# Routed FFN tiles on one core: gate and up with the weights as the stationary operand, fetched per tile by ScalarE's queue

## The chip, the core and the metric

The kernel runs on 1 core of one Trainium2 chip. The metric is the device time of one launch in microseconds (us): the median of the runs shown. The profile is of one further execution.

## What is computed

The first half of the program (an alignment by dynamic time warping between `ctx_1024` and the normed `x`, 8 batches of 100 by 361 positions) is not touched by the change. Its result is added to `x`, normed, and goes through an attention-like product and a second norm; then comes the part in question, a feed-forward layer with 8 experts, of which each of the 800 tokens uses 2:

```python
t = _layer_norm(h, ln2_g, ln2_b).reshape(-1, H)          # 800 tokens, H = 256
logits = jnp.einsum('th,eh->te', t, gate_w)
top_vals, top_idx = jax.lax.top_k(logits, TOP_K)         # TOP_K = 2 of 8
...
for e in range(NUM_EXPERTS):
    g = jnp.einsum('th,ih->ti', t, gate_proj[e])         # 1024 inner columns
    u = jnp.einsum('th,ih->ti', t, up_proj[e])
    oe = jnp.einsum('ti,hi->th', jax.nn.silu(g) * u, down_proj[e])
    out = out + comb[:, e:e + 1] * oe
```

All of it is in float32.

## The kernel before

The program is written by hand, engine by engine, with semaphores; no scheduler moves anything. The 1600 pairs of token and expert are sorted by expert into tiles of 128 slots, each tile of one expert. At most NT = 20 tiles can be needed; 16 are in use with these inputs, and the rest are skipped by branches. DVE works out, late in the program, a `table` with the expert of each tile and the place of that expert's weights, and `ends_i`, the number of tiles (`used`).

Weights lie in a ring of RING = 3 places, each with gate, up and down of one expert (3 MB in all, 8 KB in a row of a partition). SP's queue loads experts 0 to 2 early, during the alignment, and each later expert (`load_expert`) once the tiles of the expert three places before are done.

A tile t is handled in two halves q of 512 inner columns; n = 2t + q numbers the halves. The pieces on TensorE (PE), with their lines:

- `turn_in` (L1296): two transposes of the tile's 128 token rows, which POOL has gathered from memory by `fetch_rows` (L464). `inputs` on DVE (L1046) applies gain and shift and writes `tT`.
- `gate_up(n, q)` (L1307): four matmuls, gate and up by two chunks of the 256 inputs. `tT` is stationary (128 columns), the weights move (512 columns). Out come tokens by inner columns, in banks q and 2+q.
- ScalarE (ACT) takes Silu of gate (L649), DVE multiplies it by up into `hid` (L1054).
- `turn_hidden(n, q)` (L1323): four transposes of `hid` to bank 4+q, since the next product needs inner columns on the partitions; ACT copies them into `hidT` (L655).
- `down(n, q)` (L1333): four matmuls with `hidT` stationary and 256 columns of the down weights moving, added up over both halves in bank 6. DVE scales the tile's output by the routing weight (`scale`, L1060) and POOL adds it to the output in memory (`add_rows`, L482).

Every one of these float32 matmuls stands in the trace as two records, each with a weight load (PEld) of its own; a transpose is one record. In the steady loop PE's order per tile is: second gate_up of tile t, turn_in of t+1, turn_hidden and down, first gate_up of t+1, turn_hidden, down. Before the first tile PE waits for the slots (`s_index`), for both tables (`s_table` at 2), reads `used`, keeps itself busy with two matmuls (`keep_awake`, L1169), and only then turns the first rows.

Of the kernel before, what the change touches and what calls it, by code (L numbers as in the profile page):

```python
# [10 lines left out]
I32 = mybir.dt.int32  # L11
# [34 lines left out]
RING = 3  # L46
# [6 lines left out]
EW = 3 * HC * F  # L53


def align_and_route(nc, x, ctx_t, ctx_n, ln, attn_t, gate_t, gate_proj, up_proj, down_proj, out):
    with ExitStack() as stack:
# [11 lines left out]
        weights = sb("weights", [128, RING, EW])  # L69
# [85 lines left out]
        wrap = sb("wrap", [128, 2, NT])  # L155
        tile_w = sb("tile_w", [128, NT])
        table = sb("table", [1, 2, NT], I32)
# [17 lines left out]
        hid = flat[:, 1024:2048].rearrange("p (q f) -> p q f", q=2)  # L175
        row_in = flat[:, 2048:2560].rearrange("p (q h) -> p q h", q=2)
# [13 lines left out]
        wflat = weights[:, :, :].rearrange("p r n -> p (r n)")  # L190
# [38 lines left out]
        s_w = [sem(f"expert_loaded{i}") for i in range(RING)]  # L229
# [47 lines left out]
        s_sig = sem("gate_weights")  # L277
        s_gu = sem("gate_up_ready")
        s_silu = sem("silu_ready")
        s_hid = sem("hidden_ready")  # L280
        s_ht = sem("hidden_turned")
        s_htc = sem("hidden_copied")
# [50 lines left out]

        @block.sync
        def _(sp):
# [30 lines left out]
            def load_expert(e):  # L366
                r = weights[:, e % RING, :]
                n = HC * F
                sp.dma_start(r[:, 0:n], gate_proj[e]).then_inc(s_w[e % RING], 16)
                sp.dma_start(r[:, n:2 * n], up_proj[e]).then_inc(s_w[e % RING], 16)  # L370
                sp.dma_start(r[:, 2 * n:3 * n], down_proj[e]).then_inc(s_w[e % RING], 16)

            for e in range(RING):
                load_expert(e)

            for e in range(RING):
                sp.wait_ge(s_w[e], 48)
                sp.sem_inc(s_ready, 1)
# [7 lines left out]
            for e in range(RING, NE):  # L386
                last_tile = sp.value_load(ends_i[0:1, e - RING:e - RING + 1], min_val=0, max_val=NT)
                sp.wait_ge(s_down, last_tile * 2 + 1)
                load_expert(e)
                sp.wait_ge(s_w[e % RING], 48 * (e // RING + 1))  # L390
                sp.sem_inc(s_ready, 1)
# [109 lines left out]
        def _(act):  # L501
# [143 lines left out]
            def silu(n, q):  # L645
                act.wait_ge(s_gu, n + 1)
                if not isinstance(n, int) or n >= 2:
                    act.wait_ge(s_hid, n - 1)
                nc.scalar.activation(act_g[:, q, :], bank[q][:, :], ACT.Silu).then_inc(s_silu, 1)  # L649

            def copy_hidden(n, q):
                act.wait_ge(s_ht, n + 1)
                if not isinstance(n, int) or n >= 2:
                    act.wait_ge(s_down, n)
                nc.scalar.activation(hidT[:, q, :, :], bank[4 + q][:, :].rearrange("p (f j) -> p f j", f=4),  # L655
                                     ACT.Copy).then_inc(s_htc, 1)
# [4 lines left out]
            def tile(t, p):  # L661
                with act.If(t < used):
                    silu(2 * t + 1, 1)
                    copy_hidden(2 * t, 0)
                    with act.If(t + 1 < used):
                        silu(2 * t + 2, 0)
                    copy_hidden(2 * t + 1, 1)

            silu(0, 0)
            silu(1, 1)  # L670
            copy_hidden(0, 0)
            silu(2, 0)
            copy_hidden(1, 1)
# [3 lines left out]
            with act.If(used > NT - 1):  # L677
                silu(2 * NT - 1, 1)
                copy_hidden(2 * NT - 2, 0)
                copy_hidden(2 * NT - 1, 1)  # L680

        @block.vector
        def _(dve):
# [342 lines left out]
            nc.vector.tensor_scalar(wrap[:, 0, :], tile_e[:, :], float(RING), -float(RING), ALU.is_ge, ALU.mult)  # L1026
            link(nc.vector.tensor_scalar(wrap[:, 1, :], tile_e[:, :], float(2 * RING), -float(RING), ALU.is_ge, ALU.mult))
            link(nc.vector.tensor_tensor(wrap[:, 0, :], wrap[:, 0, :], wrap[:, 1, :], ALU.add))
            link(nc.vector.tensor_tensor(tile_w[:, :], wrap[:, 0, :], tile_e[:, :], ALU.add))
            nc.vector.tensor_scalar(table[:, 1, :], tile_w[0:1, :], float(EW), None, ALU.mult)  # L1030
            nc.vector.tensor_copy(table[:, 0, :], tile_e[0:1, :])
# [32 lines left out]
            inputs(0, 0)  # L1064
            hidden(0, 0)
            inputs(1, 1)
            hidden(1, 1)
            hidden(2, 0)

            def whole_tile(t, p):  # L1070
                inputs(t + 1, 1 - p)
                hidden(2 * t + 1, 1)
                scale(t - 1, 1 - p)
                hidden(2 * t + 2, 0)

            def tile(t, p):
                with dve.If(t < used):
                    with dve.If(t + 1 < used):
                        inputs(t + 1, 1 - p)
                    hidden(2 * t + 1, 1)  # L1080
                    scale(t - 1, 1 - p)
                    with dve.If(t + 1 < used):
                        hidden(2 * t + 2, 0)
# [4 lines left out]

# [5 lines left out]
            with dve.If(used > NT - 1):  # L1094
                hidden(2 * NT - 1, 1)
                scale(NT - 2, 0)
# [6 lines left out]
        def _(pe):  # L1103
# [176 lines left out]
            pe.wait_ge(s_table, 2)  # L1280
# [6 lines left out]
            def place_of(t):  # L1287
                return pe.value_load(table[0:1, 1, bass.ds(t, 1)], min_val=0, max_val=(RING - 1) * EW)
# [12 lines left out]
            def gate_up(n, q, p, at):  # L1301
                if not isinstance(n, int) or n >= 2:
                    pe.wait_ge(s_hid, n - 1)
                for k in range(2):
                    for c in range(HC):
                        nc_o = (k * HC + c) * F + q * 512
                        last = nc.tensor.matmul(bank[2 * k + q][:, :], tT[:, p, c, :], wflat[:, bass.ds(at + nc_o, 512)],  # L1307
                                                start=(c == 0), stop=(c == HC - 1))
                last.then_inc(s_gu, 1)

            def first_half(t, p):

                e, at = expert(t), place_of(t)
                pe.wait_ge(s_ready, e + 1)
                pe.wait_ge(s_in, t + 1)
                gate_up(2 * t, 0, p, at)

            def turn_hidden(n, q):
                pe.wait_ge(s_hid, n + 1)
                if not isinstance(n, int) or n >= 2:  # L1320
                    pe.wait_ge(s_htc, n - 1)
                for f in range(4):
                    last = nc.tensor.transpose(bank[4 + q][:, f * ST:(f + 1) * ST], hid[:, q, f * 128:(f + 1) * 128],  # L1323
                                               ident[:, :])
                last.then_inc(s_ht, 1)

            def down(n, q, t, p, at):
                pe.wait_ge(s_htc, n + 1)
                if q == 0 and (not isinstance(t, int) or t >= 1):
                    pe.wait_ge(s_o, t)  # L1330
                for f in range(4):
                    o = 2 * HC * F + (4 * q + f) * H
# [84 lines left out]
```

## Time and profile before

| | before |
|---|---|
| median of 3 runs (lowest to highest) | 380.67 us (380.23 to 381.64) |
| the profiled execution: its time, its span | 381.17 us, 379.4 us |
| PE busy | 290.2 us, 76% of the span |
| ACT, DVE, POOL busy | 117.7, 171.4, 55.5 us |
| moved by DMA | 41.52 MB |
| stretch of the tiles, first gate_up to last down | 185.3 to 371.6 us |

The span is divided into 40 slices of 9.5 us on the profile's page; the tiles take the slices from the 20th on. A row of the timeline gives a start, a length and a count; as matmuls are pipelined, the length of a merged row runs over the start of the next one, so the cost of a group on PE is the distance from its start to the next group's start. The chain of waits gives these distances directly.

### The profile page before, as it was taken

What the parts mean: (1) busy time and instruction counts of PE and PEld (TensorE: products, weight loads), DVE (VectorE), ACT (ScalarE), POOL (GpSimd) and SP (SyncE); (2) the same over time, 40 slices, a digit from 0 to 9 for tenths busy, and PEclk for the clock granted to TensorE, in tenths of its full rate; (3) what the DMA queues carried; (4) which work ended last, traced back from release to release, by engine and by line L of the source; (5) the groups of instructions that cost most, each with busy time, mean ns of one, the idle gap of its engine ahead of it and who ended that gap; (6) DMA issues with size and microseconds to landing.
All of it is one profiled execution on the core that took longest, in us unless ns stands there. A gap on an engine that the chain in (4) does not pass through costs nothing.

```text
span 379.4 us, 5298 instructions
## 1 busy us (share of the span) xinstructions
PE 290.2 (76%) x1228; PEld 194.8 (51%) x1229; DVE 171.4 (45%) x847; ACT 117.7 (31%) x408; POOL 55.5 (15%) x74
## 2 busy tenths in 40 slices
PE   4994666610028987835799999999999999999991
PEld 1773644510026674634446656656656656656661
DVE  3573888989996768349122212212212212212210
ACT  1473122238775237630122212212212212212210
POOL 8000000000000002202102112221212221211111
PEclk9798699965558899655799999999999999999998
DMA  8912989991000000050100117762816401192102
GB/s 197 214 47 82 123 266 268 421 407 64 1 1 3 0 0 1 2 167 13 36 14 14 17 28 256 262 219 39 332 28 246 141 16 26 14 320 54 14 2 27
DMA packets 21521, 41.52 MB, mean 109 GB/s; under 512 B 9353, under 2 KB 16873, under 8 KB 17969
## 3 DMA queue, kind: packets, MB, share of 16 engines
q1 hardware_dynamic: 14370, 36.01, 28.6%
q0 software_dynamic: 3072, 4.20, 6.8%
q10 hardware_dynamic: 4060, 1.10, 1.9%
q8 instruction: 7, 0.11, 0.1%
q14 instruction: 12, 0.10, 0.1%
HBM read 36.38 MB, written 4.91 MB: 109 GB/s over the span
## 4 chain that ended last, share of the span: by engine, by line
PE 39%; DVE 23%; issue 19%; DMA 10%; ACT 4%; POOL 3%; POOLq 0%; SPq 0%; ACTq 0%; DVEq 0%
PE bank L1307 15%; DMA out<-big,target 7%; PE bank L1333 6%; DVE cost L800 5%; PE bank L1169 5%; DVE reach L858 4%; PE bank L1208 3%; DVE cost L795 2%; POOL out L482 2%; PE bank L1133 2%; DVE shared L796 2%; DVE below L840 2%; PE bank L1323 2%; DVE reach L837 2%; ACT xT L611 1%
## 5 line engine op out<-in xcount | busy, mean ns | idle before, releaser
L1307 PE MATMUL bank<-weights,big 128*128 x256 | 116.7, 600 | 1.6 <-DVE big L1046 1.0
L1307 PEld LDWEIGHTS bank<-weights,big 128*128 128x128 f32 x256 | 49.1, 193 | 50.9 <-issue 49.4
L649 ACT ACTIVATE cost<-bank 128x512 f32<-128x512 f32 x32 | 19.1, 597 | 146.1 <-PE bank L1307 146.1
L1333 PE MATMUL bank<-weights,big 128*128 x256 | 60.7, 380 | 0.7 <-DVE big L1060 0.5
L1054 DVE TENSOR_TENSOR cost<-cost,bank 128x512 f32<-128x512 f32 x32 | 21.9, 683 | 63.7 <-ACT cost L649 63.7
L1333 PEld LDWEIGHTS bank<-weights,big 128*128 128x128 f32 x256 | 46.1, 190 | 6.2 <-issue 1.3
L1169 PE MATMUL bank<-attn_w,ident 128*128 128x256 f32 x58 | 18.5, 488 | 35.4 <-DVE reach L858 33.7
L1046 DVE TENSOR_SCALAR big<-bank,ln_w 128x128 f32<-128x128 f32 x32 | 11.7, 406 | 68.0 <-PE bank L1296 68.0
L1169 PEld LDWEIGHTS bank<-attn_w,ident 128*128 128x128 f32 x58 | 14.2, 251 | 38.4 <-issue 35.7
L464 POOL DMA_INDIRECT cost<-normed_rows,fetch x16 | 16.4, 1022 | 118.0 <-PE bank L1296 92.3
L482 POOL DMA_INDIRECT out<-big,target x16 | 25.3, 1583 | 55.4 <-DVE big L1060 55.4
L457 POOL TENSOR_TENSOR xs<-xs,ctxn 100x512 f32<-100x512 f32 x4 | 5.1, 1272 | 144.0 <-DVE ctxn L933 144.0
L1178 PE MATMUL bank<-cost,ident 128*128 128x138 f32 x38 | 10.4, 358 | 19.9 <-DVE cost L800 19.9
L1323 PEld LDWEIGHTS bank<-ident,cost 128*128 128x128 f32 x128 | 15.5, 141 | 8.5 <-issue 8.4
L655 ACT ACTIVATE big<-bank 128x512 f32<-128x512 f32 x32 | 19.0, 594 | 2.4 <-PE bank L1323 1.5
L1323 PE MATMUL bank<-ident,cost 128*128 128x128 f32 x128 | 19.2, 273 | 0.0
L858 DVE TENSOR_TENSOR_SCAN reach<-stops,below,reach 128x47 f16<-128x47 f16 x57 | 18.0, 316 | 2.0
L800 DVE TENSOR_TENSOR_SCAN cost<-shared,cost,big 128x46 f32<-128x46 f32 x57 | 17.9, 314 | 2.0
L1178 PEld LDWEIGHTS bank<-cost,ident 128*128 128x128 f32 x38 | 6.3, 207 | 23.4 <-DVE cost L800 15.2
L568 ACT ACTIVATE big<-reach 128x46 f16<-128x46 f16 x55 | 13.0, 236 | 11.3 <-DVE reach L837 9.8
L1060 DVE TENSOR_SCALAR big<-bank,slot_w 128x256 f32<-128x256 f32 x16 | 7.7, 484 | 18.6 <-PE bank L1333 18.6
L562 ACT ACTIVATE shared<-bank 128x138 bf16<-128x138 f32 x19 | 5.4, 286 | 32.8 <-PE bank L1181 32.8
(222 smaller groups left out, 389.6 us busy)
## 6 DMA issues: line engine op xcount, KB each, us to landing
weights<-gate_proj SPq DMA_DIRECT2D x8, 1024.0 KB, 5.0
weights<-up_proj SPq DMA_DIRECT2D x8, 1024.0 KB, 7.5
weights<-down_proj SPq DMA_DIRECT2D x8, 1024.0 KB, 9.8
shared<-ctx_t SPq DMA_DIRECT2D x7, 300.0 KB, 6.6
ctxn<-ctx_n SPq DMA_DIRECT2D x2, 1024.0 KB, 13.2
distance_rows<-turned SPq DMA_DIRECT2D x6, 143.8 KB
ctxn<-ctx_n SPq DMA_DIRECT2D x1, 840.0 KB, 18.4
xs<-x SPq DMA_DIRECT2D x1, 800.0 KB
```

The costliest lines, as they stand in the source:

```text
L464: pool.indirect_dma_start(row_in[:, t % 2, :], None, normed[:, :], bass.IndirectOffsetOnAxis(ap=fetch[:, t:t + 1], axis=0)).then_inc(s_row ...
L482: pool.indirect_dma_start(out[:, :], bass.IndirectOffsetOnAxis(ap=target[:, t:t + 1], axis=0), scaled[:, t % 2, :], None, compute_op=ALU.a ...
L649: nc.scalar.activation(act_g[:, q, :], bank[q][:, :], ACT.Silu).then_inc(s_silu, 1)
L655: nc.scalar.activation(hidT[:, q, :, :], bank[4 + q][:, :].rearrange("p (f j) -> p f j", f=4), ACT.Copy).then_inc(s_htc, 1)
L800: nc.vector.tensor_tensor_scan(cost[:, s + 1, 1:BR + 1], best[:, s, :], big[:, s, :], cost[:, s + 1, 0:1], ALU.min, ALU.add).then_inc(s_ce ...
L858: nc.vector.tensor_tensor_scan(reach[:, i, 1:BR + 2], stops[:, i, :], reach[:, i + 1, 0:BR + 1], below[:, i:i + 1], ALU.max, ALU.min).then ...
L1054: nc.vector.tensor_tensor(hid[:, q, :], act_g[:, q, :], bank[2 + q][:, :], ALU.mult).then_inc(s_hid, 1)
L1169: nc.tensor.matmul(bank[3][:, 0:256], ident[:, :], attn_w[:, 0, :], start=True, stop=True)
L1178: nc.tensor.matmul(differ[:, 0, :, :], ident[:, :], cost[:, s:s + GC, 0:BR], start=True, stop=False)
L1307: last = nc.tensor.matmul(bank[2 * k + q][:, :], tT[:, p, c, :], wflat[:, bass.ds(at + nc_o, 512)], start=(c == 0), stop=(c == HC - 1))
L1323: last = nc.tensor.transpose(bank[4 + q][:, f * ST:(f + 1) * ST], hid[:, q, f * 128:(f + 1) * 128], ident[:, :])
L1333: last = nc.tensor.matmul(bank[6][:, 0:H], hidT[:, q, f, :], wflat[:, bass.ds(at + o, H)], start=(q == 0 and f == 0), stop=(q == 1 and f = ...
```

## The change

Gate and up swap operands: the weights become stationary, 128 inner columns at a time, and `tT` moves with 128 columns. The result is inner columns by tokens, which is the layout that `down` wants, so `turn_hidden`, its copy on ACT and the buffer `hid` are gone, and DVE's product writes `hidT` itself. A half now has 16 matmuls of 128 by 128 by 128 in place of 4 with 512 columns, gate first; two semaphores (`s_gate`, `s_gu`) tell ACT and DVE of gate and of up.

Gate and up weights no longer lie in the ring. They have two fixed places, for even and odd tiles, and ACT's queue fetches them for every tile, also where the expert stays the same: four DMAs of 512 KB (gate and up by two halves), with the expert read from the table at run time. A place's half is fetched again once the gate_up that read it is done. SP loads tile 0's in advance. The ring, now of 5 places, holds down weights alone.

The order of PE, ACT and DVE in the tiles is new, and the wait for the second table moves from ahead of the first `turn_in` to ahead of the second `gate_up`.

```diff
-RING = 3
+RING = 5
...
+        def load_gate_up(queue, e, p, q):
+            for k, proj in enumerate((gate_proj, up_proj)):
+                queue.dma_start(gate_up_w[:, p, k, :, q * 512:(q + 1) * 512],
+                                proj.rearrange("e p (c f) -> p e c f", c=HC)[:, e, :, q * 512:(q + 1) * 512]
+                                ).then_inc(s_gw[p][q], 16)
...
+            for q in range(2):
+                load_gate_up(sp, slice(0, 1), 0, q)
             for e in range(RING):
-                load_expert(e)
+                load_down(e)
...
             def silu(n, q):
-                act.wait_ge(s_gu, n + 1)
+                act.wait_ge(s_gate, n + 1)
...
-            def copy_hidden(n, q):
...
+            def load_tile(t, p):
+                e = act.value_load(table[0:1, 0, bass.ds(t, 1)], min_val=0, max_val=NE - 1)
+                for q in range(2):
+                    if not isinstance(t, int) or t >= 2:
+                        act.wait_ge(s_gu, 2 * t - 3 + q)
+                    load_gate_up(act, bass.ds(e, 1), p, q)
...
             def tile(t, p):
                 with act.If(t < used):
+                    silu(2 * t, 0)
                     silu(2 * t + 1, 1)
...
+                    with act.If(t + 2 < used):
+                        load_tile(t + 2, p)
+
+            load_tile(1, 1)
             silu(0, 0)
             silu(1, 1)
...
+            load_tile(2, 0)
...
             def hidden(n, q):
                 dve.wait_ge(s_silu, n + 1)
+                dve.wait_ge(s_gu, n + 1)
                 if not isinstance(n, int) or n >= 2:
-                    dve.wait_ge(s_ht, n - 1)
-                nc.vector.tensor_tensor(hid[:, q, :], act_g[:, q, :], bank[2 + q][:, :], ALU.mult).then_inc(s_hid, 1)
+                    dve.wait_ge(s_down, n)
+                nc.vector.tensor_tensor(hidT[:, q, :, :], act_g[:, q, :].rearrange("p (f j) -> p f j", f=4),
+                                        bank[2 + q][:, :].rearrange("p (f j) -> p f j", f=4), ALU.mult).then_inc(s_hid, 1)
...
             def tile(t, p):
                 with dve.If(t < used):
+                    hidden(2 * t, 0)
+                    scale(t - 1, 1 - p)
                     with dve.If(t + 1 < used):
                         inputs(t + 1, 1 - p)
                     hidden(2 * t + 1, 1)
...
+            inputs(0, 0)
+            inputs(1, 1)
+            hidden(0, 0)
+            hidden(1, 1)
...
             pe.wait_ge(s_index, 1)
-            pe.wait_ge(s_table, 2)
...
+            def gate_up(n, q, p, loads):
+                pe.wait_ge(s_gw[p][q], 32 * loads)
                 if not isinstance(n, int) or n >= 2:
                     pe.wait_ge(s_hid, n - 1)
...
+                for k, ready in ((0, s_gate), (1, s_gu)):
+                    for f in range(4):
+                        for c in range(HC):
+                            o = (4 * q + f) * 128
+                            last = nc.tensor.matmul(bank[2 * k + q][:, f * ST:(f + 1) * ST], gate_up_w[:, p, k, c, o:o + 128],
+                                                    tT[:, p, c, :], start=(c == 0), stop=(c == HC - 1))
+                    last.then_inc(ready, 1)
...
-            def turn_hidden(n, q):
...
+            keep_awake(2)
+            turn_in(0, 0, 1)
+            pe.wait_ge(s_in, 1)
+            gate_up(0, 0, 0, 1)
+            turn_in(1, 1, 1)
+            pe.wait_ge(s_table, 2)
+            gate_up(1, 1, 0, 1)
             used = pe.value_load(ends_i[0:1, NE - 1:NE], min_val=NE, max_val=NT)
+            down(0, 0, 0, place_of(0))
...
+            def tile(t, p, loads, next_loads):
                 with pe.If(t < used):
+                    pe.wait_ge(s_in, t + 1)
+                    gate_up(2 * t, 0, p, loads)
+                    down(2 * t - 1, 1, t - 1, place_of(t - 1))
                     with pe.If(t + 1 < used):
+                        turn_in(t + 1, 1 - p, next_loads)
+                    gate_up(2 * t + 1, 1, p, loads)
+                    down(2 * t, 0, t, place_of(t))
```

PE in the loop, one tile of before. `big` holds `tT` and `hidT`, `cost` holds the gathered rows and `hid`; a matmul's row names the operands of both sides.

```order
L1307 MATMUL bank<-weights,big 128x512
...
L1296 MATMUL bank<-ident,cost 128x128 x2
...
L1323 MATMUL bank<-ident,cost 128x128 x4
...
L1333 MATMUL bank<-weights,big 128x256
...
L1307 MATMUL bank<-weights,big 128x512
```

The same place of the changed program, where lines have moved: L1309 is `gate_up`, L1321 is `down`.

```order
L1302 ISA
L1304 ISA
L1309 MATMUL bank<-big,weights 128x128 x16
...
L1321 MATMUL bank<-weights,big 128x256
...
L1296 MATMUL bank<-ident,cost 128x128 x2
...
L1309 MATMUL bank<-big,weights 128x128 x16
```

The four transposes of each half are gone, each half has 16 smaller matmuls, and a wait for the tile's weights (L1304) stands ahead of them.

ACT in the loop, one tile of the changed program; before, a tile had two Silus (L649) and two copies of the turned product (L655) here, and no DMA.

```order
L656 ACTIVATE cost<-bank 128x512
L653 REGISTER_ALU
L656 ACTIVATE cost<-bank 128x512
L672 REGISTER_ALU
L672 COMPARE_AND_BRANCH
L659 ISA
L659 TENSOR_LOAD table
L659 ISA x2
L662 ISA
L338 ISA
L338 DMA weights<-gate_proj 128x2x512
L338 DMA weights<-up_proj 128x2x512
```

Behind the two Silus of a tile stand now a load of the expert's number from the table and the fetches for the tile after the next, which the next tile's Silu is queued behind.

## Rows read from the trace of the kernel before

**Rows 1.** The page: its slices of 9.5 us.

```profile
PE   4994666610028987835799999999999999999991
...
PEclk9798699965558899655799999999999999999998
DMA  8912989991000000050100117762816401192102
GB/s 197 214 47 82 123 266 268 421 407 64 1 1 3 0 0 1 2 167 13 36 14 14 17 28 256 262 219 39 332 28 246 141 16 26 14 320 54 14 2 27
```

**Rows 2.** Busy time by windows: stretch, then each engine's busy us, PE clock, DMA.

```profile
290.00:300.00 10.00, 10.00 (x40) 6.56 (x39) 2.49 (x5) 2.28 (x4) 1.73 (x2) 1.00 0.76 283
```

**Rows 3.** Chain of waits in one tile of the loop: start us, us, what.

```profile
206.92 3.43 PE bank L1307 x8
210.35 0.44 PE bank L1323 x4
210.79 1.73 PE bank L1333 x8
212.52 3.43 PE bank L1307 x8
215.95 0.22 PE bank L1296 x2
216.17 0.44 PE bank L1323 x4
216.60 1.73 PE bank L1333 x8
```

**Rows 4.** Timeline of PE, alignment stretch: matmuls with 138 moving columns.

```profile
46.84 0.40 PE L1179 MATMUL bank<-cost,ident 128*128 128x138 f32 x2
47.08 0.40 PE L1180 MATMUL bank<-cost,against 128*128 128x138 f32 x2
47.31 0.40 PE L1181 MATMUL bank<-shared,against 128*128 128x138 f32 x2
```

**Rows 5.** Timeline of PEld at the first logits: weights of 100 columns, 8 moving.

```profile
150.91 0.91 PEld L1248 LDWEIGHTS bank<-gate_w,xT 128*100 128x100 f32 x8
```

**Rows 6.** The logits' line: records, ns min/median/max, first and last start.

```profile
L1248 PEld LDWEIGHTS bank<-gate_w,xT x32: 167/287/292, 150.9 to 164.9; 128*100 128x100 f32 x32
```

**Rows 7.** Chain of waits at the start of the tiles.

```profile
181.27 1.68 issue
182.95 1.13 PE bank L1169 x4
184.07 0.23 PE bank L1296 x2
...
184.33 0.74 DVE big L1046 x2
...
185.31 8.74 PE bank L1307 x16
...
194.70 0.53 issue
```

**Rows 8.** Timeline there: the tables on DVE, and the gather of rows.

```profile
177.61 1.67 POOL L464 DMA_INDIRECT cost<-normed_rows,fetch  x1 [18.54 <-DVE fetch L1009]
...
180.21 0.34 DVE L1032 CAST ends_i<-ends 1x8 int32<-1x8 f32 x1
...
181.39 1.28 ACT L649 ACT_TABLE_LOAD   x1 [13.72 <-DVE ends_i L1032]
...
181.77 0.18 DVE L1037 TENSOR_TENSOR slot_w<-slot_w,part 128x20 f32<-128x20 f32 x1
```

**Rows 9.** Timeline of PE at the last tile.

```profile
364.20 0.60 PE L1323 MATMUL bank<-ident,cost 128*128 128x128 f32 x4
...
367.50 4.10 PE L1333 MATMUL bank<-weights,big 128*128 x16 [0.54 <-DVE big L1060]
```

**Rows 10.** DMA issues: KB each, median us from issue to landing; queues.

```profile
q0 software_dynamic: 3072, 4.20, 6.8%
...
weights<-gate_proj SPq DMA_DIRECT2D x8, 1024.0 KB, 5.0
weights<-up_proj SPq DMA_DIRECT2D x8, 1024.0 KB, 7.5
```

**Rows 11.** Timeline of SP's queue: one expert's issues.

```profile
230.18 0.43 SPq L370 DMA_DIRECT2D weights<-up_proj  x1
```

**Rows 12.** Groups of the page: line, op, shapes, count, busy us, mean ns, idle before.

```profile
L649 ACT ACTIVATE cost<-bank 128x512 f32<-128x512 f32 x32 | 19.1, 597 | 146.1 <-PE bank L1307 146.1
...
L1054 DVE TENSOR_TENSOR cost<-cost,bank 128x512 f32<-128x512 f32 x32 | 21.9, 683 | 63.7 <-ACT cost L649 63.7
...
L655 ACT ACTIVATE big<-bank 128x512 f32<-128x512 f32 x32 | 19.0, 594 | 2.4 <-PE bank L1323 1.5
```

More of the change, by code:

```diff
@@ L1325, in turn_hidden @@
[L1325 to L1332, printed above, removed]
+                    o = (4 * q + f) * H
                     last = nc.tensor.matmul(bank[6][:, 0:H], hidT[:, q, f, :],
-                                            wflat[:, bass.ds(at + o, H)], start=(q == 0 and f == 0), stop=(q == 1 and f == 3))
+                                            down_w[:, bass.ds(at + o, H)], start=(q == 0 and f == 0), stop=(q == 1 and f == 3))
@@ L1344, in tile @@
                     with pe.If(t + 1 < used):
-                        turn_in(t + 1, 1 - p, loads)
-                    turn_hidden(2 * t, 0)
-                    down(2 * t - 1, 1, t - 1, 1 - p, place_of(t - 1))
-                    with pe.If(t + 1 < used):
-                        first_half(t + 1, 1 - p)
-                    turn_hidden(2 * t + 1, 1)
-                    down(2 * t, 0, t, p, here)
+                        turn_in(t + 1, 1 - p, next_loads)
+                    gate_up(2 * t + 1, 1, p, loads)
@@ L1352, in tile @@
+                    down(2 * t, 0, t, place_of(t))
                 with pe.Else():
                     with pe.If(t - 1 < used):
-                        down(2 * t - 1, 1, t - 1, 1 - p, place_of(t - 1))
-            keep_awake(2)
-            turn_in(0, 0, 1)
-            first_half(0, 0)
-            here = place_of(0)
-            gate_up(1, 1, 0, here)
-            turn_in(1, 1, 1)
-            turn_hidden(0, 0)
-            first_half(1, 1)
-            turn_hidden(1, 1)
-            down(0, 0, 0, 0, here)
+                        down(2 * t - 1, 1, t - 1, place_of(t - 1))
@@ L1366, in _ @@
             with pe.Fori(0, (NT - 2) // 2) as i:
-                tile(2 * i + 1, 1, i + 2)
-                tile(2 * i + 2, 0, i + 2)
+                tile(2 * i + 1, 1, i + 1, i + 2)
+                tile(2 * i + 2, 0, i + 2, i + 2)
             with pe.If(used > NT - 1):
-                here = place_of(NT - 1)
-                gate_up(2 * NT - 1, 1, 1, here)
-                turn_hidden(2 * NT - 2, 0)
-                down(2 * NT - 3, 1, NT - 2, 0, place_of(NT - 2))
-                turn_hidden(2 * NT - 1, 1)
@@ L1375, in _ @@
-                down(2 * NT - 2, 0, NT - 1, 1, here)
-                down(2 * NT - 1, 1, NT - 1, 1, here)
+                pe.wait_ge(s_in, NT)
+                gate_up(2 * NT - 2, 0, 1, NT // 2)
+                down(2 * NT - 3, 1, NT - 2, place_of(NT - 2))
+                gate_up(2 * NT - 1, 1, 1, NT // 2)
+                down(2 * NT - 2, 0, NT - 1, place_of(NT - 1))
+                down(2 * NT - 1, 1, NT - 1, place_of(NT - 1))
             with pe.Else():
                 with pe.If(used > NT - 2):
-                    down(2 * NT - 3, 1, NT - 2, 0, place_of(NT - 2))
+                    down(2 * NT - 3, 1, NT - 2, place_of(NT - 2))
```

103 lines of the change are left out of this document (33 added, 70 removed).

## The prediction

> **What bounds the kernel now.** I read the page's slices first: from the 21st on PE shows 9 in every slice but the last, and the granted clock 9 [rows 1]. The window inside that stretch says it outright: PE busy 10.00 of 10 us at a granted clock of 1.00 (the upper of its two levels, 2.4 GHz), while DVE and ACT are busy 2.49 and 2.28 us [rows 2]. So a tile costs what PE's own records cost, and the chain of waits gives these without the overlap of the records: 3.43 us for a half's gate_up, 0.44 for turn_hidden, 1.73 for down, and 0.22 for turn_in once per tile [rows 3]. One tile is 2 x (3.43 + 0.44 + 1.73) + 0.22 = 11.42 us; from 206.92 to 218.33 the chain shows 11.41, so nothing on PE waits in the loop. Sixteen tiles make 182.7 us, and the stretch from 185.31 to the end of the last record at 367.50 + 4.10 = 371.60 us [rows 7, 9] is 186.3: the rest is start and end, below.
>
> All of the change's terms therefore come down to two questions: what a record with 128 stationary and 128 moving columns costs on PE, and whether the fetched weights are there in time.
>
> **Term 1, turn_hidden goes.** 0.44 x 2 = 0.88 us a tile [rows 3], all on PE and so on the path. Its copy on ACT and the wait for that were hidden, and bring nothing.
>
> **Term 2, gate_up in small pieces.** A half has 8 records of 512 columns now, 3.43 / 8 = 0.429 us each. It will have 16 matmuls, 32 records of 128 moving columns. If the moving columns alone count, a record costs a quarter, 0.107, and the half the same 3.43. Each record also needs its own weight load of 128 columns, which was hidden under 0.429 us and now has 0.107 to hide in; no row shows this shape of float32 product, so I bound it.
> From below: the transposes, 128 by 128, stand 0.44 / 4 = 0.11 apart [rows 3], 0.109 if I take 0.22 / 2 and rounding into account. Half: 32 x 0.109 = 3.49.
> From above: the matmuls with 138 moving columns and 128 stationary ones start 47.31 - 47.08 = 0.23 apart by pairs, 0.1175 for a record [rows 4], and moving columns alone would make 138 / 512 x 0.429 = 0.116. So loading 128 columns takes at most 0.1175. Half: 3.76.
> Between them: at the logits 8 moving columns cost next to nothing and the load is what is left. The eight loads take 0.91 us, of which the first waits 0.216 behind an older matmul of 256 columns (down's 1.73 / 8) and the last one's own length is 0.167; 0.527 / 6 = 0.088 for 100 columns [rows 3, 5, 6], in proportion 0.112 for 128. I take 0.112, since this is the row where the load itself sets the pace. Half: 3.58, so 0.15 x 2 = 0.30 us a tile is lost, with 0.12 and 0.66 as ends.
> A new tile is 2 x (3.58 + 1.73) + 0.22 = 10.84 us, 0.58 less than 11.42: over 16 tiles 9.3 us gained (ends 12.2 and 3.5).
>
> The page "TensorE: Matmul & The Clock Gate" of the Trainium skill, Part 3, under what overlaps and what doesn't, says that weight loads overlap with running matmuls only when their row group differs. That speaks against this change: all loads here fill the whole array. In this trace pairs of 128-column load and 138-column matmul follow each other every 0.1175 us [rows 4], so the trace does not agree; what it would make of the time is the fourth rival.
>
> **Term 3, start of the tiles.** PE stands from 181.27 to 182.95 waiting for the second table and reading `used`, then keeps awake for 1.13 us, turns the rows and waits for inputs on DVE, 184.33 to 185.07 [rows 7]. With the table's wait moved behind, keep_awake can begin at 181.27. DVE is then the later one: it ends its sums at 181.77 + 0.18 = 181.95 [rows 8] and reads a register first, for which I take the 0.85 us that ACT needed (180.55 to 181.39) [rows 8]; inputs then start near 182.9. That is 1.4 us earlier (ends: nothing, should the gathered rows, issued at 177.61 to 179.28, land late, and 1.7).
> The first two halves took 8.74 us of which 2 x 3.43 + 0.16 overlap is due: 1.7 us too long, and the granted clock in the profile's slices dips at the 20th, to 0.7 (half of it near the lower level, 1.2 GHz) [rows 1, 7]. That the new start meets the same half clock is the plain assumption; not met at all, it gives 1.7 more, and a longer stay costs about as much.
> The 0.53 us at 194.70 is the wait for tile 1's inputs, which DVE does behind a product [rows 7]; in the new order they come ahead of it. 0.5 us gained.
>
> **Term 4, the end.** From 364.20, the end of the last gate_up, to 371.60 are 7.40 us, of which 3 x 1.73 + 2 x 0.44 + 0.16 overlap are work: 1.2 us of waits [rows 9], for the scaling of the tile before and for the copy of the turned product. The new order has two downs behind the last gate_up, whose inputs are ready under the first of them: 1.2 us gained (at worst none of it). The scatter and the drain behind stay.
>
> **The fetches.** These cost nothing while they are covered. Each tile now brings 2.10 MB. Two 1 MB issues in a row landed 5.0 and 7.5 us after issue [rows 10]. Half 0 of tile t+2 is issued once tile t's second Silu is done and a register is loaded, 3.58 + 1.73 + 0.22 + 1.79 + 0.60 + 0.85 = 8.8 us into the tile [rows 3, 8, 12], and is needed 2 x 10.84 us after its start: 13 us of cover for 5 to 7.5. For tile 1 the table is there at 180.55 [rows 8]; two register loads of 0.85 and four issues of 0.43 [rows 11] end near 184, the halves land by 191.5, and tile 0's work ends at 183.9 + 1.7 + 2 x 3.58 + 0.22 + 1.73 = 194.7. ACT has the four issues and the register load more, 4 x 0.43 + 0.85 = 2.6 us, and two copies of 0.59 fewer [rows 12], of 10.84. Queued behind them is the next tile's Silu, and behind that DVE's product and down: the product could end at 3.58 + 0.68 = 4.3 us into that tile, and down wants it at 2 x 3.58 + 1.73 + 0.22 = 9.1, so 4.8 us are to spare. If the cover is gone, PE stops at the new wait and each tile lasts as long as its transfers. The five-place ring asks less of SP's queue than before. The gathers on POOL's queue share the DMA engines, but each has a tile's time and more.
>
> **Sum.** 9.3 + 1.4 + 0.5 + 1.2 = 12.4 us. The profiled execution took 381.17, 0.5 above the median of 380.67; so 368.8 against its own time, and 368.3 as a median.
>
> **The rivals.**
> First, the load does not hide fully, 0.1175 a record: 16 x 0.36 = 5.8 us less gain, 374.1. For it: the only rows with 128 loaded columns in a float32 product stand there; against it: 138 moving columns explain them.
> Second, small new waits on PE: a sequencer that has twice as many records to hand over, register loads in front of down. In the loop of before four register loads a tile stay hidden and PE shows no gap [rows 2, 3]. At 0.2 us a half it is 6.4 us, 374.7.
> Third, slower than before: the transfers set the pace. The pieces are now 2 KB rows instead of 8 KB. A tile needs 2.10 MB of gate and up, 0.26 of gathers and scatters (4.20 MB over 16 [rows 10]) and about 0.2 of down: 2.56 MB. Gains outside the loop are 3.1 us, or 0.2 a tile, so the change turns into a loss from 11.6 us a tile on, below 220 GB/s; PE waits below 236. For it: the first two slices, which move pieces of 2 KB and less, show 197 and 214 GB/s with the DMA engines at 8 and 9 tenths [rows 1]; at 205, 12.5 us a tile, 15 x 1.08 - 3.1 = 13 us slower, 394. Against it: 421 GB/s in the 8th slice, and 283 at a share of 0.76, or 370 in full [rows 1, 2]; pieces in the first slices were mostly 800 bytes.
> Fourth, by the page's rule: load and matmul in turn, 0.107 + 0.107 a record, 64 x 0.214 = 13.7 us of gate_up a tile where 6.86 stood, 16 x 6.0 = 96 us more after turn_hidden, 473.
>
> **How the numbers follow.** What can be told from no change is about 0.5%, 1.9 us. The forecast, with record costs from 0.109 to 0.113 and the clock either way at the start, has 0.72 (364 to 370.5); the first rival 0.09, the second 0.09, the third 0.08, the fourth 0.02. Faster by over 0.5%: the forecast, the first and nearly all of the second, 0.88; within 0.5%, a second rival twice as dear or a third at its threshold, 0.03; slower 0.09. The range goes from 0.109 and no half clock (368.3 - 2.9 - 1.7 = 363.7, rounded to 364) to the first rival's 374; it leaves out the fetch rivals and the worst waits.
>
> **What would show it.** In the profile after: gate_up groups of 3.5 to 3.6 us for 32 records; a tile every 10.8 us in the chain; no record of turned products; PE busy in every window at clock 1.00; first gate_up near 184; nobody waiting on DMA at the weights' tile. Wrong would be PE idle ended by the fetches of gate_proj or up_proj (third rival), records 0.118 or 0.21 apart (first, fourth), or gaps with "issue" in the loop (second).

## The result, and the profile after

| | before | after |
|---|---|---|
| median of 4 runs each (lowest to highest) | 381.15 us (380.23 to 382.46) | 366.75 us (365.84 to 367.52) |
| ratio after to before | | 0.9619, 95% interval 0.9581 to 0.9657 |
| the profiled execution: its time, its span | 381.17, 379.4 us | 366.7, 365.0 us |
| first gate_up to the end of the last down | 185.31 to 371.60 us | 182.83 to 357.12 us |
| PE busy | 290.2 us | 278.6 us |

The kernel is 14.4 us faster, 3.8%; 12.4 us were forecast. Here and below a ratio compares runs that lie within 1.5% of the fastest of their kernel; the one run that does not is named where it belongs. The page of the changed kernel shows the same picture as [rows 1]: PE at 9 through the tiles, and the clock at its upper level there.

```profile
PE 278.6 (76%) x1868; PEld 246.1 (67%) x1869; DVE 170.7 (47%) x845; ACT 100.3 (27%) x377; POOL 55.6 (15%) x74
...
PE   5995566630007797762799999999999999999991
...
PEclk9699599965555899965699999999999999999997
DMA  8913979990000000004086879979976767786311
GB/s 184 233 37 106 123 193 290 378 385 12 2 0 1 3 0 0 3 25 154 29 273 233 242 198 316 310 214 304 301 240 175 211 199 227 244 243 194 79 14 16
```

What differs is the DMA line: in the tiles' slices it stands at 6 to 9 up to the last three, where [rows 1] had 0 to 9 in bursts. 58.32 MB are moved in place of 41.52. The window of the same stretch as [rows 2] (busy us and counts of PE, PEld, DVE, ACT, POOL; clock, DMA share, GB/s):

```profile
290.00:300.00 10.00, 10.00 (x80) 9.64 (x79) 2.35 (x5) 1.19 (x2) 2.58 (x2) 1.00 0.72 228
```

PE is still busy 10.00 of 10 us, but now so is the weight load: 9.64 us, where it had 6.56. The chain of waits from the start of the tiles on (start us, us, what), which answers to [rows 3] and [rows 7]; L1275 is the marks, 16 small products that are PE's last work ahead of the tiles and that the change leaves alone, and L1048 is DVE's `inputs`:

```profile
179.95 0.46 PE bank L1275 x16
...
182.04 0.74 DVE big L1048 x2
...
182.83 3.84 PE bank L1309 x32
186.67 0.22 PE bank L1296 x2
186.88 3.57 PE bank L1309 x32
190.46 0.23 issue
190.69 1.99 PE bank L1321 x8
192.68 3.57 PE bank L1309 x32
196.25 1.73 PE bank L1321 x8
```

A half's gate_up (L1309) takes 3.57 us for 32 records, 0.1116 each; turn_hidden is absent; down (L1321) has its 1.73 as before. A tile is 2 x (3.57 + 1.73) + 0.22 = 10.82 us, where 11.42 stood. The timeline of PE at the last tile, beside [rows 9]:

```profile
347.82 1.89 PE L1321 MATMUL bank<-weights,big 128*128 x8
349.55 3.73 PE L1309 MATMUL bank<-big,weights 128*128 128x128 f32 x32
353.12 4.00 PE L1321 MATMUL bank<-weights,big 128*128 x16
```

From 353.12, the end of the last gate_up, two downs take 4.00 us, of which 2 x 1.73 + 0.16 overlap = 3.62 are work. And the view of waits in the tiles (engine and what it does, what it waited for: us in total, times, longest us) has little for PE:

```profile
PE bank L1309 <- DVE big L1048: 1.0, 1, 1.0
...
PEld bank L1296 <- DMA cost<-normed_rows,fetch: 0.5, 1, 0.5
...
PE bank L1321 <- issue: 0.2, 1, 0.2
```

No row there has PE waiting for `gate_proj` or `up_proj`. The fetches (KB each, median us from issue to landing):

```profile
weights<-gate_proj ACTq DMA_DIRECT2D x30, 512.0 KB, 5.8
weights<-up_proj ACTq DMA_DIRECT2D x30, 512.0 KB, 7.1
weights<-down_proj SPq DMA_DIRECT2D x8, 1024.0 KB, 18.1
```

Where the 14.5 us between the two profiles lie: the first gate_up starts 2.48 earlier. From there on, the loop gives 16 x (11.42 - 10.82) = 9.6; the first two halves, 1.7 us too long in [rows 7], take 0.27 more than later ones now (3.84 - 3.57), 1.4; the end gives the waits 7.40 - 3 x 1.73 - 2 x 0.44 - 0.16 = 1.2 of before less the 4.00 - 3.62 = 0.4 that is left, 0.8. The 0.53 us of [rows 7] at tile 1 are gone, and 0.23 + 0.26 us of waiting ahead of and in the first down (190.46, 190.69) have taken their place. 2.48 + 9.6 + 1.4 + 0.8 = 14.3 of 14.5.

### The profile page after: what moved, and what is told of

It is laid out like the page before. It is cut to its first block, busy times and chain, and to the rows that moved or that the text cites. A ratio compares the mean times of both kernels' runs of the same rounds, so it can differ in the third digit from the quotient of the medians.

```text
span 365.0 us, 6461 instructions
## 1 busy us (share of the span) xinstructions
PE 278.6 (76%) x1868; PEld 246.1 (67%) x1869; DVE 170.7 (47%) x845; ACT 100.3 (27%) x377; POOL 55.6 (15%) x74
## 2 busy tenths in 40 slices
DMA packets 36627, 58.32 MB, mean 160 GB/s; under 512 B 10121, under 2 KB 17641, under 8 KB 35121
## 4 chain that ended last, share of the span: by engine, by line
issue 36%; DVE 24%; PE 20%; POOL 7%; DMA 7%; ACT 4%; DVEq 0%; POOLq 0%; SPq 0%; ACTq 0%
POOL out L489 5%; DVE cost L804 5%; PE bank L1170 4%; DMA out<-big,target 4%; DVE reach L862 4%; PE bank L1209 3%; PE bank L1309 3%; DVE cost L799 2%; PE bank L1134 2%; DVE shared L800 2%; DVE below L844 2%; POOL cost L471 2%; DVE reach L841 2%; ACT xT L618 1%; DMA ctxn<-x 1%
## 5 line engine op out<-in xcount | busy, mean ns | idle before, releaser
L1309 PE MATMUL bank<-big,weights 128*128 128x128 f32 x1024 | 119.7, 275 | 1.0 <-DVE big L1048 1.0
L1309 PEld LDWEIGHTS bank<-big,weights 128*128 128x128 f32 x1024 | 118.0, 192 | 2.2 <-DVE big L1048 1.2
L1057 DVE TENSOR_TENSOR big<-cost,bank 128x512 f32<-128x512 f32 x32 | 22.0, 687 | 110.9 <-PE bank L1309 75.2
L1321 PE MATMUL bank<-weights,big 128*128 x256 | 61.0, 381 | 0.3 <-issue 0.2
L1321 PEld LDWEIGHTS bank<-weights,big 128*128 128x128 f32 x256 | 46.1, 190 | 5.9 <-issue 0.9
L1170 PE MATMUL bank<-attn_w,ident 128*128 128x256 f32 x58 | 17.7, 471 | 33.7 <-DVE reach L862 33.7
L1048 DVE TENSOR_SCALAR big<-bank,ln_w 128x128 f32<-128x128 f32 x32 | 11.6, 403 | 5.1 <-PE bank L1296 5.1
L1134 PE MATMUL bank<-shared,weights 128*114 128x300 f32 x32 | 12.8, 488 | 0.8 <-DVE weights L729 0.8
L1209 PE MATMUL bank<-ctxn,turned 128*100 128x256 f32 (+1 forms) x48 | 12.1, 418 | 1.6 <-DVE turned L894 1.6
L581 ACT ACTIVATE shared<-shared 128x46 f16<-128x46 f16 x54 | 12.1, 225 | 0.0
```

The costliest lines, as they stand in the source:

```text
L1057: nc.vector.tensor_tensor(hidT[:, q, :, :], act_g[:, q, :].rearrange("p (f j) -> p f j", f=4), bank[2 + q][:, :].rearrange("p (f j) -> p f ...
L1134: nc.tensor.matmul(o[0:JT, 0:cut], xturn[:, b, c, :], ctx_at[g][0][:, c, :, b % 2, :], start=(c == 0), stop=False)
L1170: nc.tensor.matmul(bank[3][:, 0:256], ident[:, :], attn_w[:, 0, :], start=True, stop=True)
L1209: last = nc.tensor.matmul(bank[4 + g][0:J, b % 2 * H:(b % 2 + 1) * H], stage[0:CROWS[c], c, b, :], ctxn[0:CROWS[c], c, b, :], start=(c == ...
L1309: last = nc.tensor.matmul(bank[2 * k + q][:, f * ST:(f + 1) * ST], gate_up_w[:, p, k, c, o:o + 128], tT[:, p, c, :], start=(c == 0), stop= ...
L1321: last = nc.tensor.matmul(bank[6][:, 0:H], hidT[:, q, f, :], down_w[:, bass.ds(at + o, H)], start=(q == 0 and f == 0), stop=(q == 1 and f ...
```

## The experiments

The theory: the transposes and the waits at start and end paid, gate_up lost a little because the load of 128 columns sets its pace, and the fetches are covered. The rivals put the gain or the limit elsewhere: in the moving columns, in the transfers, in ACT's and DVE's order, or in the granted clock. First the changed kernel itself, unchanged, beside the runs that follow.

> The changed kernel once more, as the reference for the runs beside it: 366.8 us, a tile every 10.82 us, by every theory.

366.96 us, ratio 0.9615 [0.9578, 0.9652], and a second profile with its first gate_up at 182.85: the result and its profile repeat.

**The transposes put back** (their result is unused):

```diff
                 for f in range(4):
+                    nc.tensor.transpose(bank[4 + q][:, f * ST:(f + 1) * ST], hidT[:, q, f, :], ident[:, :])
+                for f in range(4):
                     o = (4 * q + f) * H
```

> The changed kernel with the four transposes of each half put back ahead of down, their result left unused. If the removed transposes were worth their PE time, 32 x 0.44 = 14 us come back: 380.8 us, a tile every 11.7 us. Rival: the gain came from elsewhere (start, end, shorter waits) and the transposes fill time that PE has: under 3 us, below 370 us.

379.57 us, ratio 0.9959 [0.9943, 0.9975]: 12.6 us of the 14.4 are given back. The chain of this run in the loop (L1320 is the transposes, L1323 is down):

```profile
191.85 3.57 PE bank L1309 x32
195.42 0.44 PE bank L1320 x4
195.86 1.73 PE bank L1323 x8
```

0.44 a half stands on the path again, as in [rows 3], so 0.88 a tile, 14.1 over 16. From the first gate_up to the end of the last down this profile has 187.5 us (181.66 to 369.20) and the changed kernel's 174.3 (182.83 to 357.12): 13.2. Of the missing 0.9, 0.4 are the waits that the end had left, which the last transposes fill. The profiled execution began its tiles 1.2 us sooner than the changed kernel's, ahead of anything that the edit touches; why its earlier stages ran quicker isn't known.

**The moving side or the load.** Both edits leave out a quarter of each gate_up matmul: the first computes 96 of a tile's 128 slots, the second 96 of each 128 inner columns; the rest of the product is left as it was. (The idle matmuls ahead of the program write all banks in both.)

```diff
-  matmul(bank[2 * k + q][:, f * ST:(f + 1) * ST], gate_up_w[:, p, k, c, o:o + 128], tT[:, p, c, :], ...)
+  matmul(bank[2 * k + q][:, f * ST:f * ST + 96], gate_up_w[:, p, k, c, o:o + 128], tT[:, p, c, 0:96], ...)
```

```diff
-  matmul(bank[2 * k + q][:, f * ST:(f + 1) * ST], gate_up_w[:, p, k, c, o:o + 128], tT[:, p, c, :], ...)
+  matmul(bank[2 * k + q][0:96, f * ST:(f + 1) * ST], gate_up_w[:, p, k, c, o:o + 96], tT[:, p, c, :], ...)
```

> The changed kernel with 96 of the 128 moving columns in gate_up (a quarter of each tile's tokens is left out of gate and up). If the load of 128 stationary columns sets the pace of a record, 0.112 us stays and so does the time: 366.8 us, a tile every 10.8 us. Rival: the moving columns set it, 0.082 a record, 1024 x 0.03 = 30 us less: 336 us.

> The changed kernel with 96 of the 128 stationary columns in gate_up (a quarter of the inner columns is left out of gate and up), 128 moving as before. If the load sets the pace and the moving columns lie just under it, a record falls from 0.112 to the transposes' 0.109: 1024 x 0.0026 = 2.7 us less, 364 us. Rival: load and moving columns come one after the other in part, then the record falls in proportion to the load, to about 0.09: 20 us less, 346 us. By moving columns alone: 366.8.

Fewer moving columns: 366.82 us, ratio 0.9622 [0.9582, 0.9662], no change. Its chain:

```profile
183.71 3.81 PE bank L1309 x32
...
187.74 3.55 PE bank L1309 x32
...
193.50 3.54 PE bank L1309 x32
```

Fewer stationary columns: 363.9 us, ratio 0.9568 [0.9519, 0.9617], 3.1 us less. Its chain:

```profile
184.96 3.49 PE bank L1309 x32
...
190.71 3.49 PE bank L1309 x32
```

So the load of 128 columns sets the pace, at 3.55 / 32 = 0.111 us; with a shorter load a record takes 3.49 / 32 = 0.109, near the 0.107 of 128 moving columns [rows 3]. The two sides are only 4% apart. Not all of the 3.1 us come from there: from the first gate_up to the end of the last down the profile has 172.6 us (181.00 to 353.57), 1.7 less than the changed kernel's 174.3. The 0.08 of each half's gate_up would be 2.6; the downs behind them, 1.77 us in place of 1.73, take some of it back. The other 1.4 lie outside the tiles, which began 1.8 us sooner in this execution.

**Silu made to wait for up as well**, so that ACT starts half a group later:

```diff
-                act.wait_ge(s_gate, n + 1)
+                act.wait_ge(s_gu, n + 1)
```

> The changed kernel, but ACT's Silu waits for up too, not for gate alone. By the sum down has 4.8 us to spare and the later Silu, 1.8 us, stays hidden: 366.8 us. Rival: the chain from gate_up over ACT and DVE to down is tight, and the earlier gate is what keeps PE fed: 0.5 to 1 us a half, 383 us or more.

366.89 us, ratio 0.9613 [0.9578, 0.9647]. At least the 1.8 us by which Silu starts later are to spare ahead of down: the second semaphore (`s_gate`) buys nothing here.

**Each fetch made twice**, into places that are free by then, and PE waits for both:

```diff
+                if queue is act_queue:
+                    queue.dma_start(second[p][q][k], proj...[:, e, :, q * 512:(q + 1) * 512]).then_inc(s_gw[p][q], 16)
...
-                pe.wait_ge(s_gw[p][q], 32 * loads)
+                pe.wait_ge(s_gw[p][q], 64 * loads - (32 if p == 0 else 0))
```

> The changed kernel, with every fetch of ACT's queue made twice, the second copy to unused memory, and PE waiting for both: 4.19 MB of weights and 0.46 MB of the rest per tile. If the margin is what the sum said, the transfers now set the pace: at 350 to 370 GB/s 12.6 to 13.3 us a tile, 15 x 1.8 to 2.5 = 27 to 37 us more, 394 to 404 us, and PE idle ended by DMA in front of gate_up. Rival: the fetches are far from any limit: 366.8 us. Third case: ACT's eight issues of 0.6 us and not the transfers delay the next Silu.

386.15 us in two runs, ratio 1.0134 [1.0057, 1.021]. That is slower than the kernel before, but by less than forecast for a bound by transfers. The page, and the waits in the tiles:

```profile
DMA  8923999940000000141999999999999999999941
GB/s 201 207 72 77 116 307 276 414 181 2 0 1 3 0 0 3 41 130 49 322 393 377 374 383 399 378 372 394 383 377 373 381 384 378 377 375 373 394 102 15
```

```profile
ACT cost L668 <- issue: 130.8, 13, 11.9
...
PE bank L1321 <- DMA cost<-up_proj: 3.2, 4, 1.8
```

The DMA engines are at 9 in every slice of the loop and move 372 to 399 GB/s, where 350 to 370 had been assumed; hence the smaller loss. PE's gate_up (L1321) waits for copies of `up_proj`, 8.8 us over all their places, and PE waits 2.2 for DVE, whose products stand behind ACT's Silu (L668) and so behind the eight issues; PE is also busy 7.4 us longer, 286.0 for 278.6. So most of PE's waiting is for data, and the third rival's mechanism is real. But at twice the traffic it costs 5%; at the changed kernel's own, some 2.56 MB in 10.82 us or 237 GB/s, there is room of over half. The Trainium skill's page "DMA: Bandwidth & Descriptors", section Bandwidth, has each of two cores that stream from one HBM domain at roughly 358 GB/s. This run, with one core at work, moved 372 to 399; no run here has two.

**The fetch issued a tile later**, for the next tile instead of the one after it, so that the second place is free but unused for a tile:

```diff
-                    with act.If(t + 2 < used):
-                        load_tile(t + 2, p)
-
-            load_tile(1, 1)
+                    with act.If(t + 1 < used):
+                        load_tile(t + 1, 1 - p)
...
-            load_tile(2, 0)
+            load_tile(1, 1)
```

> The changed kernel, with the fetch for the next tile in place of the one for the tile after it, so that half 0 has some 2 us of cover and not 13. If landing takes the 5.8 to 7.1 us that the profile gives, PE waits 4.5 to 5.7 us a tile: 68 to 86 us more, 434 to 452 us. Rival: the transfers are fast enough to need no second place: under 10 us more.

461.01 us in two runs, ratio 1.2098 [1.203, 1.2166], 94 us slower than the changed kernel and more than forecast. Its waits, and its windows over one tile:

```profile
PE bank L1308 <- DMA weights<-up_proj: 66.2, 15, 5.5
```

```profile
255.00:260.00 5.00, 4.81 (x36) 4.25 (x34) 1.29 (x3) 0.60 (x1) 2.31 (x2) 1.00 0.93 290
260.00:264.00 4.00, 0.00 (x0) 0.00 (x0) 0.00 (x0) 0.00 (x0) 0.00 (x0) 1.00 0.84 280
264.00:271.00 7.00, 6.28 (x29) 6.29 (x30) 0.00 (x0) 0.60 (x1) 0.00 (x0) 0.51 0.31 120
```

15 waits cost 66.2 us. The other 28 are the half clock (the lower level): behind the 4 us in which PE stands, the granted clock is 0.51 (1.2 GHz) for 7 us, and PE's busy time grows from 278.6 to 307.3 us. So the fetch two tiles ahead, with two places, is what makes the change pay: without the lead the kernel is a fifth slower than before.

**The start.** PE reads the second table and `used` ahead of keep_awake again. The edit ran twice, in two sets of runs.

```diff
+            pe.wait_ge(s_table, 2)
+            used = pe.value_load(ends_i[0:1, NE - 1:NE], min_val=NE, max_val=NT)
             keep_awake(2)
...
-            pe.wait_ge(s_table, 2)
             gate_up(1, 1, 0, 1)
-            used = pe.value_load(ends_i[0:1, NE - 1:NE], min_val=NE, max_val=NT)
```

> The changed kernel, but PE again waits for the second table and reads the number of tiles ahead of keep_awake and the first turn_in, as before the change. If the start is worth what the sum said, 1.4 us come back, and up to 1.7 more where the first gate_up meets the half clock again: 368.2 to 369.9 us, first gate_up 1.4 us later. Rival: the start is worth nothing and only the clock's moment made the difference: 366.8 us.

> The changed kernel with the start of before: PE waits for the second table and reads the number of tiles ahead of the two keep_awake matmuls, as in the first run of this edit, for a second profile and a narrower interval. Theory 1, the moved wait itself is worth 1.4 us: 367.9 to 368.8, and the profile has the first gate_up 1.0 to 1.7 us later than the changed kernel's 182.8, with the granted clock as it is there. Theory 2, the start is decided by the granted clock that it meets and the order is worth nothing: 366.5 to 367.2, and the profile shows the first gate_up within 0.5 us of 182.8 where the clock is 1.00 from 179 on, and later where it is not.

The first gave a ratio of 0.9593 [0.9577, 0.9609], the second 367.69 us and 0.9655 [0.9608, 0.9703]: by the first not slower than the changed kernel at all, by the second's interval up to 3 us slower. The first ratio is of four runs, 365.60 to 367.94 us; the fifth, the profiled one, took 372.92 and is left out of it: its granted clock stood at 0.50 from 174 to 190 us, and its first group took 6.66 us. The profile of the second set (370.48 us, near the top of its 365.85 to 370.95) shows what the old start can cost, in the chain and in the windows:

```profile
185.12 5.46 PE bank L1309 x32
```

```profile
182.00:185.00 3.00, 1.34 (x6) 0.96 (x6) 0.73 (x3) 0.62 (x1) 0.43 (x1) 1.00 0.52 178
185.00:188.00 3.00, 2.88 (x14) 2.89 (x15) 0.06 (x1) 0.66 (x1) 0.51 (x1) 0.55 0.97 314
```

The first gate_up is 2.3 us later and, at a clock of 0.55, 1.6 us longer: 3.9 us, and this execution is 3.8 us above the changed kernel's profiled one. But 1.1 of the 2.3 lie ahead of the start: the marks and the ten records before them take 5.26 us in place of 4.12, as the clock rose later. From the end of the marks to the first gate_up it is 3.74 us for 2.42, so 1.3 for the wait; with 1.6 for the clock, and less 0.5 because the first down follows at once here, the old start costs some 2.4 us in this execution.

The other runs have no profile, but each has its mean granted clock, and by that the two sets agree better than by their medians. The changed kernel has 12 runs (its two sets and the one with the later Silu), from 366.7 to 367.9 us at clocks of 0.879 to 0.881 down to 365.1 at 0.890 and 0.894; the old start's quick runs had 0.889 to 0.898. Of its eleven runs six lie at clocks that the changed kernel's cover, and all six are above the straight line through those 12, by 0.5 to 2.2 us, 1.1 in the mean. That is an estimate, and rather a low one, as the half clock of the start itself lowers a run's mean; but it has the old start slower in both sets.

**The new start alone, in the kernel before** (tile 0's expert and place are constants, tile 1's rows are turned between tile 0's halves, the table's wait and `used` come behind, and DVE makes tile 1's inputs ahead of its first product):

```diff
+            inputs(1, 1)
             hidden(0, 0)
-            inputs(1, 1)
...
-            pe.wait_ge(s_table, 2)
...
-            first_half(0, 0)
-            here = place_of(0)
-            gate_up(1, 1, 0, here)
+            pe.wait_ge(s_ready, 1)
+            pe.wait_ge(s_in, 1)
+            gate_up(0, 0, 0, 0)
             turn_in(1, 1, 1)
+            pe.wait_ge(s_table, 2)
+            gate_up(1, 1, 0, 0)
+            used = pe.value_load(ends_i[0:1, NE - 1:NE], min_val=NE, max_val=NT)
```

> The kernel before with only the start and its order changed: tile 0's place and expert are constants, the wait for the second table stands ahead of the second gate_up, the rows of tile 1 are turned between the two halves of tile 0, and DVE's inputs of tile 1 come ahead of its first product. Terms 3 of the prediction's sum hold (1.4 and 0.5 us): 379.0, ratio 0.995. The earlier clock comes with it (first groups at 3.5 us a half and not 8.74 for two): 377.2, ratio 0.990. The start is worth nothing in time: 380.9, ratio 1.000.

376.98 us, ratio 0.9895 [0.9859, 0.9932]: 4.0 us from the start alone, as the case with the clock has it. Its chain (L1274 is the marks, L1306 gate_up, L1322 turn_hidden):

```profile
178.64 0.57 PE bank L1274 x16
...
181.72 3.67 PE bank L1306 x8
...
185.61 3.44 PE bank L1306 x8
189.05 0.44 PE bank L1322 x4
```

From the end of the marks to the first gate_up 2.5 us pass, where [rows 7] has 4.0: 1.5 for the moved wait. The two halves take 7.1 us in place of 8.74: 1.6 for the clock. And at 189.05 turn_hidden follows at once: 0.5 for the inputs of tile 1. That is 3.6 of the 4.0. (This execution came to its marks 1.8 us sooner than [rows 7], so only distances from there on are compared.)

**The kernel before once more**, for a second profile of its start:

> The kernel before, unchanged, for a second profile of its start. If the granted clock at the start of its tiles is a property of the kernel, this profile again shows 0.50 until about 181.8 and from 185 to 188.6, and the first two halves take 8.7 us. If it differs from run to run, they take anything from 7.0 to 14 us. The time is 380.9 either way.

381.66 us, ratio 1.0012 [0.9986, 1.0038]. Its chain:

```profile
180.14 0.44 PE bank L1274 x16
180.58 1.90 issue
182.47 1.99 PE bank L1169 x4
184.46 0.44 PE bank L1296 x2
...
185.90 8.86 PE bank L1307 x16
```

The clock had risen earlier than in [rows 7] (the marks take 0.44 us, 0.80 there), and still the first two halves take 8.86 us, at a clock of 0.50 from 183 to 189: the half clock behind PE's stand was there both times.

**The changed kernel without the two keep_awake matmuls** ahead of the first turn_in:

```diff
-            keep_awake(2)
             turn_in(0, 0, 1)
```

> The changed kernel without the two keep_awake matmuls ahead of the first turn_in; PE then stands idle from the end of the marks to the first rows. If these two matmuls hold the granted clock up, the first group of 32 records takes up to 6.7 us at 0.50 and the time is 368.5 to 370. If DVE's inputs are the later side in any case and the clock does not depend on it, nothing changes: 366.5 to 367.2, with the first gate_up at 182.8.

368.48 us, ratio 0.965 [0.9591, 0.9709]; by the times alone that is not told apart from the changed kernel. The profile (368.26 us) shows where the first group went:

```profile
182.42 5.47 PE bank L1309 x32
```

```profile
180.00:182.00 2.00, 0.35 (x2) 0.11 (x2) 0.94 (x5) 0.00 (x0) 0.94 (x1) 1.00 0.38 72
182.00:183.00 1.00, 0.58 (x5) 0.58 (x6) 0.36 (x2) 0.00 (x0) 0.00 (x0) 1.00 0.79 227
183.00:186.00 3.00, 3.00 (x17) 3.00 (x16) 0.00 (x0) 1.60 (x2) 0.00 (x0) 0.51 0.93 277
```

PE was busy 0.35 of the 2 us from 180 on, and from 183 the clock is 0.51. The changed kernel's own windows there:

```profile
180.00:182.00 2.00, 1.78 (x21) 1.08 (x16) 0.88 (x6) 0.00 (x0) 0.82 (x1) 1.00 0.43 121
...
184.00:188.00 4.00, 4.00 (x38) 4.00 (x38) 1.07 (x3) 1.88 (x2) 0.84 (x1) 1.00 0.99 309
```

With keep_awake it was busy 1.78, and the clock stayed at 1.00. So with the new start these matmuls do what the old one made impossible: they fill the time until the inputs are there.

Weights as the stationary operand with gate and up left in the old ring were not tried, so what the two fixed places cost or save by themselves stays open.

## Why the prediction was right, and where it was not

**The bound** held: PE is busy 10.00 of 10 us in the loop, before and after.

**Term 1** (0.88 us a tile) is shown by the transposes put back: 0.44 us a half in the chain, and 13.2 us over the tiles.

**Term 2** took 0.112 us a record from the logits' loads and got 0.1116; 3.58 us a half became 3.57, the tile 10.82 in place of 10.84. The reason behind it held too: fewer moving columns change nothing, fewer stationary ones do. It was no lucky figure: the loads of [rows 5] start 0.21 us apart once and then 0.09, as the term had worked out. The first rival's 0.1175 falls with that, and so does the fourth's turn-taking, which would need 0.21. That one came from the page "TensorE: Matmul & The Clock Gate" of the Trainium skill, Part 3; the same page's Part 2, in the step on loading, has the load of the next weights pulled ahead of running matmuls also when it goes to the background weight buffer. The records side with Part 2: in 10 us PE is busy for 10.00 and the weight load for 9.64.

**Term 3** is the step that failed. Its first part, 1.4 us for the moved wait, was about right: from the end of the marks to the first gate_up 4.0 us became 2.4 in the changed kernel and 2.5 with the new start alone. But "that the new start meets the same half clock is the plain assumption" was wrong: the new start does not meet it, and the term was short by 1.4 us in the changed kernel (1.6 with the new start alone), which the text had priced (1.7) and not taken. What it overlooked stands in [rows 7] themselves: PE's 1.68 us of waiting come just before the clock falls. Four profiles have PE stand there and the clock up, or rising meanwhile (two of the kernel before, the old start in the second set, the changed kernel without keep_awake); all show the half clock in the first group; the nine in which keep_awake follows the marks at once do not. Nor does it hang on when the clock rose: the second profile of the kernel before had it up early and met the half clock, and the run with 96 moving columns had it up as late as [rows 7] (its marks take 0.81 us) and its first group took 3.81 us at 1.00.

**The 0.5 us** of tile 1 were gained in the kernel with the new start alone, but in the changed kernel a wait of the same size stands ahead of its first down. The old start, which reads `used` earlier, has no such wait in its second profile, so it belongs to the register load that moved there. **Term 4** gave 0.8 us of 1.2, as 0.4 us of waiting is left in the last two downs.

**The fetches** are covered, as said. An issue takes 0.56 to 0.58 us in the median, not the 0.43 of SP's, and the second Silu of a tile ends 7.9 us into it, the issue beginning at 8.3; the landing took 5.8 to 7.1 of the 13 us. The third rival's condition (220 GB/s) lies far below what the queues can do here. The second rival's waits didn't come in the loop.

So against its own time the sum is 9.3 + 1.4 + 0.5 + 1.2 = 12.4, and what came was 9.6, 2.5 to the first gate_up, 1.4 of half clock, 0 and 0.8. Of the 2.5 the moved wait is 1.6; 1.1 is a clock that rose sooner in that execution, as it did in the second one of the kernel before, less 0.3 by which its earlier stages were later. So the sum came nearer to the result than its terms did: 0.5 and 0.4 us too much stood against the half clock that it left out.

## What to carry to other kernels

To take transposes away by swapping operands, compare the load of the new stationary operand with the columns that move over it: at 128 by 128 in float32 the two were 4% apart (0.1116 us, and 0.107 as a quarter of a record of 512), so the swap cost 0.28 us a tile and saved 0.88. Weights fetched anew for every use can be free if they are issued early enough to cover their landing, here 13 us for 5.8 to 7.1: the same fetch one tile later cost 94 us, 28 of them by the clock. Where PE stands ahead of its longest stretch, read the granted clock behind the wait as well, and count what it costs beside the wait itself.

## What the runs showed of the hardware

A wait of PE can cost more than its length. With the late fetch PE waited 4.4 us a tile; in the tile shown, 7 us at a granted clock of 0.51 followed, and over 15 waits 28 us came on top of 66. At the start of the tiles 1.7 us of standing cost 1.6 us more. Where two matmuls of no use filled that time, the clock stayed at 1.00.

With each fetch made twice, gate and up in 2 KB rows on ACT's queue, with down's on SP's and gathers on POOL's, moved at 372 to 399 GB/s once nothing else held them back; the first slices of the program, at 8 to 9 tenths, show 184 to 233 with smaller pieces, and are no guide to these.

In float32 a weight load of 96 columns beside 128 moving ones gives a record every 0.109 us, and one of 128 beside 96 moving ones every 0.111: load and product overlap almost fully, and the longer of the two sets the pace.
